# Gate's low-rank products beside the decay's, with norms, first-token mixing and chunk products moved between VectorE, ScalarE and GpSimd

## The edit

The 32-column gate part of the first low-rank product (with maa_w1) leaves its own place and is interleaved with the decay's product with td_w1. One tanh serves both. The gate part of the second (with maa_w2) is interleaved with the decay's product with td_w2, and the stack of the gate's mix comes in as one more row of that weight, so that VectorE needs two instructions for this mix instead of five. ScalarE normalises the second half of the first layer norm and applies gn_w and gn_b of the first half. It also mixes the first token. VectorE makes the mixing input of the second half, formerly made by ScalarE and GpSimd. GpSimd makes 15 chunks instead of 14, in two buffers, and issues the product of a chunk ahead of the addition of the one before. VectorE reads half of its one product straight from PSUM. The order of the work on every engine is changed accordingly.

```diff
-DVE_KV = 2
+DVE_KV = 1
...
-        products_now = sb("products_now", P, CROWS, T)
+        products_now = [sb("products_now", P, CROWS, T)[:, :, :], vT[:, :, :].rearrange("p m (a t) -> p (m a) t", t=T)]
...
-            return states[:, c, :, :] if h * NCH + c < DVE_KV else products_now
+            n = h * NCH + c
+            return states[:, c, :, :] if n < DVE_KV else products_now[n % 2]
...
-            def front_w1_gate():
-                ps = claim(0, "w1b")
-                for s in range(SL):
-                    last = mm(ps[DD:DD + DM, 0:T], maa_w1[:, s, P:NMIX * DM], xx[:, s, :], start=(s == 0), stop=(s == SL - 1))
+            def front_w1(h):
+                ps = claim(h, "w1")
+                for s in range(SL):
+                    pe.wait_ge(xx1_ready, s + 1)
+                    last = mm(ps[:, 0:T], maa_w1[:, s, 0:P], xx1[:, s, :], start=(s == 0), stop=(s == SL - 1))
...
+                mixing_input = xx if h == 0 else xx1
+                for s in range(SL):
+                    mm(ps[0:DD, 0:T], td_w1[:, s, :], xm[MIX_W][:, s, :], start=(s == 0), stop=(s == SL - 1))
+                    last = mm(ps[DD:DD + DM, 0:T], maa_w1[:, s, P:NMIX * DM], mixing_input[:, s, :], start=(s == 0), stop=(s == SL - 1))
                 last.then_inc(front_filled, 1)
 
...
+            def decay_and_gate(h):
+
                 pe.wait_ge(tw_ready, h + 1)
-                ps = slots(claim(h, use))
-                for s in slots_of:
-                    last = mm(ps[:, s, :], td_w2[:, s, :], tw[:, toks(h)], start=True, stop=True)
+                use, slots_of = ("td2s", range(1, SL)) if h == 0 else ("td2", range(SL))
+                ps, of_gate = slots(claim(h, use)), slots(claim(h, "m4"))
+                for s in range(SL):
+                    if s in slots_of:
+                        decay = mm(ps[:, s, :], td_w2[:, s, :], tw[:, toks(h)], start=True, stop=True)
+                        if s == SL - 1:
+                            decay.then_inc(front_filled, 1)
+                    last = mm(of_gate[:, s, :], maa_w2b[:, s, :], h_b[:, toks(h)], start=True, stop=True)
                 last.then_inc(front_filled, 1)
 
             def wkv_bonus(h):
...
             def back_residual(h):
                 if h > 0:
-                    pe.wait_ge(xr2_ready, h * SL)
+                    pe.wait_ge(xk2_ready, SL)
+                    pe.wait_ge(xr2_scaled, SL)
...
             spread(0)
-            td_out(0, "td2", range(0, 1))
+            first_decay()
             project(0, "k0", "Wk", MIX_K, range(0, 1))
             spread(1)
-            td_out(0, "td2s", range(1, SL))
+            decay_and_gate(0)
             front_xnT(1)
             spread(2)
             spread(3)
             project(0, "k", "Wk", MIX_K, range(1, SL))
-            front_w1_gate()
             front_w1(1)
-            mix(0, MIX_G)
             mix(1, MIX_V, MIX_K)
             project(0, "r", "Wr", MIX_R)
...
             td_hidden(1)
             wkv_reduce(0, 0)
-            td_out(1)
+            decay_and_gate(1)
             wkv_bonus_out(0)
             project(0, "g", "Wg", MIX_G)
             wkv_reduce(0, 1)
             project(1, "r", "Wr", MIX_R)
-            mix(1, MIX_G)
             wkv_reduce(0, 2)
             wkv_reduce(0, 3)
+            wkv_bonus(1)
+            head_variance(0)
             back_residual(0)
-            project(1, "g", "Wg", MIX_G, range(0, 1), last_part=False)
-            head_variance(0)
-            project(1, "g", "Wg", MIX_G, range(1, SL))
+            project(1, "g", "Wg", MIX_G)
             back_wo(0)
-            wkv_bonus(1)
             wkv_reduce(1, 0)
             wkv_bonus_out(1)
...
             wkv_reduce(1, 2)
+            back_residual(1)
             back_fr(0)
             wkv_reduce(1, 3)
-            back_residual(1)
...
+            def mix_gate(h):
+
+                if h > 0:
+                    dve.wait_ge(sx1_ready, SL)
+                    dve.wait_ge(front_filled, filled(1, "v"))
+                ps = slots(front_bank(h, "m4"))
+                dve.wait_ge(front_filled, filled(h, "m4"))
+                v.tensor_tensor(ps, ps, sx[:, :, toks(h)], ALU.mult).then_inc(mixed[MIX_G], 1)
+                dve.wait_ge(mixed[MIX_G], h + 1)
+                to = xm[MIX_G] if h == 0 else xm[MIX_V]
+                v.tensor_tensor(to[:, :, :], ps, xa[:, :, h * T + 1:(h + 1) * T + 1], ALU.add).then_inc(xm_ready[MIX_G], 1)
+
+            def second_input():
+
+                for s in range(SL):
+                    dve.wait_ge(sx1_ready, s + 1)
+                    v.scalar_tensor_tensor(xx1[:, s, :], sx[:, s, toks(1)], vecs["maa_x"][:, s:s + 1], xa[:, s, T + 1:2 * T + 1], ALU.mult, ALU.add).then_inc(xx1_ready, 1)
...
+            def first_products():
+
                 dve.wait_ge(k_second_ready, 1)
                 dve.wait_ge(k_first0_ready, 1)
-                dve.wait_ge(spread_ready, GP * (gp + 1))
-                v.tensor_tensor(*kv_operands(h, c), ALU.mult).then_inc(kv_ready, 1)
+                k_row = k_mod[:, 0, toks(0)].unsqueeze(1).to_broadcast([P, SL, T])
+                dve.wait_ge(spread_ready, 1)
+                v.tensor_tensor(states[:, 0, 0:SL, :], vrep[:, 0, :, toks(0)], k_row, ALU.mult).then_inc(kv_ready, 1)
+                dve.wait_ge(front_filled, filled(0, "spread1"))
+                v.tensor_tensor(states[:, 0, SL:2 * SL, :], slots(front_bank(0, "spread1")), k_row, ALU.mult).then_inc(kv_ready, 1)
...
             def back_scale(h):
+                if h == 0:
+                    v.reciprocal(rstd[:, toks(0)], rstd[:, toks(0)]).then_inc(grstd_ready, 1)
+                    dve.wait_ge(grstd_ready, 1)
+                    r_row = rstd[:, toks(0)].unsqueeze(1).to_broadcast([P, SL, T])
+                    v.tensor_tensor(yw[:, :, toks(0)], slots(reduce_bank), r_row, ALU.mult).then_inc(scaled, 1)
+                    return
...
+            def back_gate():
+
+                dve.wait_ge(gate_ready, 1)
+                dve.wait_ge(affine_ready, SL)
+                v.tensor_tensor(yw[:, :, toks(0)], slots(reduce_bank), gate[:, :, toks(0)], ALU.mult).then_inc(normed, SL)
...
-            front_ln_apply(1)
             mix(0, MIX_R)
             first_decay()
             first_key()
-            wkv_kv(0, 0)
+            first_products()
             wkv_add(0, 0)
             wkv_scan(0, 0)
-            wkv_kv(0, 1)
-            wkv_add(0, 1)
+            second_input()
+            mix_gate(0)
             decay_of_pairs(0)
-            wkv_scan(0, 1)
             mix(1, MIX_V)
             mix(1, MIX_K)
+            wkv_scan(0, 1)
             wkv_bonus(0)
             wkv_receptance(0)
+            wkv_prod(0, 0, 2)
+            mix(1, MIX_W)
             wkv_scan(0, 2)
-            mix(0, MIX_G)
+            mix(1, MIX_R)
             wkv_scan(0, 3)
-            mix(1, MIX_W)
-            wkv_prod(0, 0, 2)
-            mix(1, MIX_R)
             wkv_bonus_v(0)
             wkv_prod(0, 2, 2)
             wkv_scan(0, 4)
+            mix_gate(1)
             wkv_scan(0, 5)
             wkv_prod(0, 4, 2)
             decay_of_pairs(1)
             wkv_scan(0, 6)
             wkv_scan(0, 7)
             wkv_prod(0, 6, 2)
-            mix(1, MIX_G)
             wkv_bonus(1)
             wkv_receptance(1)
             wkv_scan(1, 0)
+            wkv_bonus_v(1)
+            back_scale(0)
             wkv_scan(1, 1)
-            back_weight(0)
-            back_scale(0)
+            back_gate()
             wkv_prod(1, 0, 2)
             wkv_scan(1, 2)
             back_ln(0)
+            back_first_rstd()
             wkv_scan(1, 3)
-            wkv_bonus_v(1)
             wkv_prod(1, 2, 2)
             wkv_scan(1, 4)
             back_first_keys()
...
+            def front_apply():
+
+                act.wait_ge(mv_ready, NH)
+                a(ln2_neg_mean[:, :], ln_mv[:, 1, 0:1], ACT.Copy, scale=-1.0).then_inc(neg_mean_ready, 1)
+                act.wait_ge(neg_mean_ready, 1)
+                act.wait_ge(lrstd_ready, NH)
+                a(ln2_shift[:, :], ln2_neg_mean[:, :], ACT.Copy, scale=ln_rstd[:, 1:2]).then_inc(mean_scaled, 1)
+                act.wait_ge(mean_scaled, 1)
+                a(xn[:, 1, :].rearrange("p (s g h) -> p h g s", s=SL, g=G), x_res[:, 1, :].rearrange("p (h g s) -> p h g s", s=SL, g=G),
+                  ACT.Identity, bias=ln2_shift[:, 0:1], scale=ln_rstd[:, 1:2]).then_inc(xn_ready, 1)
...
             def spread(g):
+                if g == 1:
+                    act.wait_ge(kv_ready, GP)
                 a(vrep[:, g, :, toks(0)], slots(front_bank(0, f"spread{g}")), ACT.Copy).then_inc(spread_ready, 1)
...
+            def back_affine():
+
+                act.wait_ge(scaled, 1)
+                for s in range(SL):
+                    a(slots(reduce_bank)[:, s, :], yw[:, s, toks(0)], ACT.Identity, bias=vecs["gn_b"][:, s:s + 1], scale=vecs["gn_w"][:, s:s + 1]).then_inc(affine_ready, 1)
...
```

(151 more changed lines are left out.)

53 lines of the change are left out of this document (18 added, 35 removed), and 6 rows, old and new, of the table FRONT_BANKS.

## The program it belongs to

```
xa  = layernorm(x, ln1);  sx = previous token of xa - xa
xxx = tanh((xa + sx*maa_x) @ maa_w1)            # 5 mixes of 32 columns
xk, xw, xv, xr, xg = xa + sx*(maa_stack + xxx_f @ maa_w2_f)
w = exp(-exp(time_decay + tanh(xw @ td_w1) @ td_w2))
r, k, v = xr @ Wr.T, xk @ Wk.T, xv @ Wv.T;  g = silu(xg @ Wg.T)
for each token:  a = k v^T;  out = r (u*a + s);  s = a + w*s    # per head
x1  = x + (groupnorm(out)*gn_w + gn_b) * g @ Wo.T
xc  = layernorm(x1, ln2);  sx2 = previous token of xc - xc
out = x1 + sigmoid((xc + sx2*ffn_r) @ Wfr.T) * (relu((xc + sx2*ffn_k) @ Wfk.T)**2 @ Wfv.T)
```

## Baseline

| | |
|---|---|
| time, median of 3 runs | 139.49 us (138.6 to 140.99) |
| profiled execution's own time | 138.49 us |
| its span, slowest core | 136.7 us (all cores 134.7 to 136.7) |
| TensorE matmul busy | 122.1 us (89%) |
| VectorE busy | 98.9 us (72%) |
| ScalarE busy | 56.7 us (41%) |
| GpSimd busy | 64.6 us (47%) |
| granted TensorE clock, all cores | 0.987 to 1.000 of full speed |

### Its profile

The page is one execution under the profiler, slowest core; times in us unless marked ns, Lnnn a source line. Parts: engine busy times, 40 slices in busy tenths (PEclk is TensorE's granted clock), DMA queues, the critical chain, the costliest instruction groups (busy, mean ns, idle before and its releaser), DMA issues. The chain is left out here.

```text
span 136.7 us, 2321 instructions; the slowest of 8 cores (134.7 to 136.7 us)
## 1 busy us (share of the span) xinstructions
PE 122.1 (89%) x830; PEld 88.3 (65%) x830; DVE 98.9 (72%) x198; ACT 56.7 (41%) x141; POOL 64.6 (47%) x60
## 2 busy tenths in 40 slices
PE   6779899799999999999999999496879988999960
PEld 6726695579666899999597849252575344487540
DVE  1013899789979719999999999989899745567040
ACT  4021925440549760024522982927435252144200
POOL 0000739121003899999989999999494000100000
PEclk9999999999999999999999999999999999999997
DMA  2999999999810000025520000000000000000101
GB/s 28 240 255 307 291 381 327 344 369 321 316 41 2 0 5 0 0 46 107 104 54 0 2 0 5 2 0 0 0 5 0 0 0 0 0 0 35 41 16 66
DMA packets 6027, 12.69 MB, mean 93 GB/s; under 512 B 928, under 2 KB 4000, under 8 KB 4992
## 3 DMA queue, kind: packets, MB, share of 16 engines
q1 hardware_dynamic: 6016, 12.54, 30.3%
HBM read 10.97 MB, written 0.52 MB: 84 GB/s over the span
## 5 line engine op out<-in xcount | busy, mean ns | idle before, releaser
L1372 POOL TENSOR_TENSOR products_now<-vrep,ctx_in 128x1024 f32<-128x1024 f32 x14 | 33.1, 2362 | 1.9 <-POOL pairs L1379 1.7
L898 DVE TENSOR_TENSOR_SCAN pairs<-bank,pairs 128x260 f32<-128x260 f32 x32 | 20.2, 679 | 0.1
L911 DVE TENSOR_TENSOR states<-pairs,bank 128x2048 f32<-128x2048 f32 (+1 forms) x9 | 18.4, 2047 | 0.7 <-DVE pairs L898 0.4
L1379 POOL TENSOR_TENSOR pairs<-products_now 128x512 f32<-128x512 f32 x14 | 14.5, 1039 | 1.4
L801 DVE SCALAR_TENSOR_TENSOR bank<-bank,consts,sx 128x128 f32<-128x128 f32 x36 | 10.1, 348 | 2.9 <-PE bank L451 2.9
L564 PE MATMUL bank<-Wo,exp_T 128*128 128x512 f32 x16 | 7.4, 605 | 2.8 <-DVE exp_T L930 1.9
L1415 POOL TENSOR_SCALAR vrep<-vrep,sum_inv 128x512 f32<-128x512 f32 x4 | 2.7, 693 | 14.2 <-DVE sum_inv L750 14.2
L526 PE MATMUL bank<-states,heads 128*32 128x512 f32 x64 | 8.6, 604 | 0.1
L477 PEld LDWEIGHTS bank<-xm,Wk 128*128 128x128 f32 x64 | 7.4, 192 | 1.1 <-issue 0.8
L477 PE MATMUL bank<-xm,Wk 128*128 128x128 f32 x64 | 7.9, 280 | 0.0
L477 PEld LDWEIGHTS bank<-xm,Wr 128*128 128x128 f32 x64 | 7.3, 192 | 1.0 <-issue 0.8
(11 more groups left out here) (174 smaller groups left out, 252.8 us busy)
## 6 DMA issues: line engine op xcount, KB each, us to landing
Wv<-in_Wv SPq DMA_DIRECT2D x1, 1024.0 KB, 9.9
Wk<-in_Wk SPq DMA_DIRECT2D x1, 1024.0 KB, 12.2
Wr<-in_Wr SPq DMA_DIRECT2D x1, 1024.0 KB, 14.0
Wg<-in_Wg SPq DMA_DIRECT2D x1, 1024.0 KB, 16.5
Wo<-in_Wo SPq DMA_DIRECT2D x1, 1024.0 KB, 19.3
Wfk<-in_Wfk SPq DMA_DIRECT2D x1, 1024.0 KB, 21.4
Wfr<-in_Wfr SPq DMA_DIRECT2D x1, 1024.0 KB, 25.0
Wfv<-in_Wfv SPq DMA_DIRECT2D x1, 1024.0 KB, 26.7
```

The costliest lines, as they stand in the source:

```text
L898: v.tensor_tensor_scan(st, w, st, 0.0, ALU.mult, ALU.add).then_inc(scanned, 1)
L911: v.tensor_tensor(out, st, r_row, ALU.mult).then_inc(prod_ready, n)
L1372: g_.tensor_tensor(*kv_operands(h, c), ALU.mult).then_inc(pool_kv_ready, 1)
L1379: g_.tensor_tensor(*add_operands(h, c), ALU.add).then_inc(pool_added, 1)
```

## Timing with the edit

New time over old: 1.065, so slower.

The changed kernel took 148.23 us (median of 4 runs, 146.71 to 156.38) where the kernel before took 139.55 us. The ratio is 1.065, 95% interval 1.055 to 1.075. The prediction was 137.3 us, range 135.0 to 139.4.

The account below looks back on a forecast made before the run. TensorE and VectorE were taken as nearly full from 45 to 109 us, then a 27 us serial tail. From 139.5 us, 1.6 at the last reduction and 0.6 for norms and tables gave 137.3 us, range 135.0 to 139.4.

Parts of the forecast that it names:

- the last product of half 0 1.4 us earlier: End of VectorE's full stretch: of the 2.6 us gained at its entry, 1.4 us was to be left here.
- The gate's products as nearly free: On TensorE: the gate's products interleaved in other rows nearly free, as 15 interleaved 32-row products took 1.05 us together.
- The start of half 1's mixing on VectorE: VectorE's entry to the second half, formerly at 50.83 after waiting 2.93 us: expected 2.6 us earlier.
- a wait for TensorE's bonus sum: Inside VectorE's full stretch: a new wait of 0.3 us for this sum.
- The moved scan and gate mixes: VectorE's full stretch: scan 1 (1.3 us) and half 1's gate mix (1.4 us) enter, half 0's gate mix (1.8 us) leaves.
- the output product Wo of half 0: TensorE: formerly at 87.81 after 1.87 us of waiting, then held by TensorE's own queue at about 86.4.
- the prediction's 2.7 us: Gain of 2.7 us ahead of the residual and the receptance product, before the last reduction.
- The residual moved ahead of the receptance product: Before the last reduction: this move costs 1.1 of the 2.7 us gained before it.
- GpSimd's 15 chunks: GpSimd: 15 chunks at 3.5 us fit, since the second buffer removes waits of 0.17 us.
- the last reduction 1.6 us earlier: Start of the 27 us serial tail: the last reduction gains 1.6 us, taken off the kernel's time.
- gate products that don't overlap as a way to 141 us: Slower case: spread copy holds ScalarE, gate products lengthen the decay's path by 2 us, GpSimd's chunks late: 141 us.

## Looking back

### Why the prediction was wrong

**Main cause.** In the changed kernel TensorE waits 3.24 us for VectorE ahead of the last reduction of half 0, and this wait lowers its granted clock: to the 1.2 GHz level for 3 to 7 us on most cores, and to 0.81 from there to the end on some. The time is that of the slowest core, so one core at 0.81 is enough. With the wait filled by products of ones the changed kernel took 140.91 us instead of 148.23. With a wait of 3.28 us and nothing else of the change, the kernel before took 147.17 us instead of 140.22 beside it. That delay kept VectorE busy for 3.4 us, so not all of its 7 us is the clock's; but the core that saw only one spell of half clock ended at 137.0 us and the two at 0.81 from 93 us on at 144.8 and 145.0. By the filled kernel about 7.3 of the 8.7 us lost are the clock's. The prediction has neither this wait nor any term for the clock: it put the last product of half 0 1.4 us earlier, and it came 3.3 us later (medians 78.5 and 81.7 us).

**The gate's products as nearly free: the step that failed first.** The prediction took the price of 15 products of 32 rows in different row groups (1.05 us) for both places where the gate's products were interleaved. It holds for the second product (with maa_w2 and td_w2), whose 16 instructions took 1.2 us for decay and gate together. It doesn't hold for the first (with maa_w1 and td_w1), where the two parts share all 128 rows and differ in columns: 2.9 us alternating (in both halves), 2.1 us one after the other, 1.09 us for the decay alone. What left one place on TensorE came back, larger, in a place on VectorE's path. The start of half 1's mixing on VectorE was expected 2.6 us earlier and came 0.7 us earlier (medians of the cores, 50.1 and 49.4 us). Later VectorE waited 1.78 us where 0.3 us was allowed. The prediction called this a wait for TensorE's bonus sum, but that was ready 2.9 us before; VectorE waited for the half 1 instance of those products, since its next instructions overwrite the buffer with the gate's input. With the gate's products behind the decay's this wait was 0.99 us.

**VectorE's stretch.** From that start to the last product of half 0 the prediction had a net growth of 1.2 us (2.6 gained, 1.4 left); it was 3.9 us (28.4 to 32.3). The moved scan and gate mixes, counted as 0.9 us, came to about 0.7. The waiting above was put 1.5 us too small. The rest, 1.5 us, is an effect that the prediction didn't have: VectorE's pair decay, an instruction with both inputs in SBUF, ended only 0.3 us after GpSimd's product and took 1.88 us instead of 0.42. Before, it happened to start at 73.93 us, 0.03 us ahead of the end of one GpSimd instruction and 0.2 us ahead of the next. Put one place earlier it took 0.72 us; where VectorE came 0.01 us ahead of GpSimd it took 0.42 us and GpSimd's product 2.67 instead of 2.40. The Trainium skill, SBUF — State Buffer, section "SBUF: two separate sides", states that a VectorE instruction with two SBUF inputs and a GpSimd instruction that reads SBUF exclude each other for a whole instruction. These rows agree, in both directions. The pair decay of half 0 (128x192) shows it too, 1.28 us instead of 0.53 inside a GpSimd product, but there VectorE had 2.01 us to wait afterwards.

**What was right, and by how much.** At full clock the output product Wo of half 0 was held mostly by TensorE's own queue, as predicted: on core 2, the one core without the half clock, it waited 0.21 us instead of 1.87 and began 8.2 us after VectorE's last product, where before it began 8.6 us after. The norms and the first token moved to ScalarE brought 0.7 us between Wo and the FFN's first product (12.2 to 11.5 us), where the prediction's 2.7 us, less 1.4 at Wo, needs 1.3. The residual moved ahead of the receptance product gave 0.7 us back (9.55 to 10.28 us from the FFN's first product to the end of the last reduction; 1.1 had been counted). GpSimd's 15 chunks came every 3.54 us in half 0 (3.5 predicted) and VectorE never waited for one, though not for the reason given: the gaps of 0.17 us that the second buffer was to remove are still there. All this is small beside the wait.

**How the sum stands.** The prediction had the last reduction 1.6 us earlier. At full clock it ended 2.6 us later (medians of the full-clock cores: 111.4 us with the wait filled, 108.9 before), and VectorE's work 2.4 us later (134.6 and 132.2). The kernel as a whole then lost only 1.3% (interval -0.1 to 2.6%), as the last stores were shorter. With the pair decay out of GpSimd's way as well, it took 139.74 us, where the fastest three of seven runs of the kernel before beside it took 139.7 to 140.6: the rest of the change is worth about nothing. The prediction did name gate products that don't overlap as a way to 141 us, with a small chance. They came, and with the wait filled the kernel took 140.9 us; but GpSimd's chunks, late in that account, were not late, and the pair decay is not in it, so the closeness of the two numbers is luck.

### What to carry to other kernels

Before moving work, look for the longest wait of TensorE that the new order makes, not only for the sum: here a wait of about 3 us cost up to twice its length, as the slowest core sets the time, and in 16 of the 17 runs with such a wait some core's mean clock was 0.934 or below. Idle products in a free bank brought that back (148.23 to 140.91 us), and removing part of the wait as well did better (139.74). Where VectorE and GpSimd are both full, allow for a VectorE product with two SBUF inputs the length of GpSimd's instruction beside it (up to 2.65 us was measured for one of 0.42), since its own length holds only if it happens to come first. Look for one instance of an instruction that is far longer than its like: the hold shows as busy time, not as a wait. When a buffer is shared anew, ask which wait guards it, and whether it lies on a full engine. Products that differ in rows can be priced as overlapped only from a row with that very shape; products that differ in columns and use all rows are another case.

### What the runs showed that I had not expected

- A wait on TensorE of 3.2 to 3.3 us was followed by half clock on seven of eight cores in the changed kernel and on all eight in the kernel before with the delay. One of 1.86 us did it on one core of eight in the profiled execution. The kernel before has a wait of 1.87 us itself (ahead of Wo), and in its profiled execution three of its cores had one spell of half clock behind it (a mean of 0.66 over 87 to 92 us on core 0), without any 0.81 to follow; no core's mean was below 0.987.
- Among the profiled executions 0.81 appeared only in two with a wait of 3.2 to 3.3 us: 5 us behind the half clock on two cores of the delayed kernel, over 20 us behind it on others, and on core 2 of the changed kernel with no half clock at all. The Trainium skill, TensorE: Matmul & The Clock Gate, section "Seeing it yourself", tells of a peak-current limit that takes a die to 13/16 (0.81) of the clock. The level agrees. Here the cores of one die did not fall together, but in pairs: in the changed kernel cores 2 and 3 were at 0.81 and cores 0 and 1 of the same die at 1.00; in the delayed one cores 0 and 1 fell at 93 us, 2 and 3 near 110, 6 and 7 near 109. Why resuming after a wait brings it on, and whether several cores have to resume together, was not tried and stays open.
- A long wait is not the only way to a low clock. In 9 of the 20 runs of the kernel before beside the experiments some core's mean clock was below 0.96, and once two cores' was 0.831 (153.11 us), where one spell of half clock leaves 0.987. These runs have no trace, so whether its own wait of 1.87 us starts it stays open. In the eight runs of the two kernels with filled waits no core's mean was below 0.986.
- The last store took longer in the kernel before: on five of its cores 3.2 to 4.1 us passed between VectorE's last instruction and the end of the span, on the other three, and on all eight of the changed kernel, 2.0 to 2.2 us. This hides about 1.5 us of the changed kernel's loss at full clock. Its cause was not tested.
